# Expert stage of an attention and mixture-of-experts layer: the down result is evicted by ScalarE, and GpSimd adds the old rows

**Profiler page.** The page is one execution under the profiler, slowest core; times in us unless marked ns, Lnnn a source line. Parts: engine busy times, 40 slices in busy tenths (PEclk is TensorE's granted clock), DMA queues, the critical chain, the costliest instruction groups (busy, mean ns, idle before and its releaser), DMA issues. The chain is left out here.

```text
span 3467.6 us, 65876 instructions
## 1 busy us (share of the span) xinstructions
PE 3120.3 (90%) x23334; PEld 2100.3 (61%) x23334; DVE 2632.9 (76%) x4622; ACT 2271.4 (66%) x5009; POOL 829.7 (24%) x930
## 2 busy tenths in 40 slices
PE   6966999999999999999998557999999999999998
PEld 4443434343444343434442247999999999999998
DVE  5426888888888888888884596777767776767675
ACT  2321877787777877777777355666666665656564
POOL 0011111111111111111111003444444444434343
PEclk9985999999999999999999658999999999999999
DMA  7762011111101111111000505555555555555552
GB/s 255 226 211 70 29 50 50 50 50 50 42 30 32 50 50 50 50 50 44 29 30 1 211 21 213 201 211 209 200 218 192 220 190 216 195 214 192 218 191 85
DMA packets 113534, 424.59 MB, mean 122 GB/s; under 512 B 29814, under 2 KB 31872, under 8 KB 82496
## 3 DMA queue, kind: packets, MB, share of 16 engines
q1 hardware_dynamic: 87648, 367.14, 29.6%
q0 software_dynamic: 24992, 52.29, 4.9%
q10 hardware_dynamic: 576, 1.05, 0.1%
HBM read 337.20 MB, written 85.79 MB: 122 GB/s over the span
## 5 line engine op out<-in xcount | busy, mean ns | idle before, releaser
L601 ACT ACTIVATE probs<-scores 128x512 f32<-128x512 f32 (+3 forms) x2560 | 1227.0, 532 | 424.4 <-PE scores L746 374.9
L617 DVE TENSOR_REDUCE maxima<-fill 128x2 f32<-128x1024 f32 x768 | 908.8, 1220 | 102.8 <-PE fill L699 96.8
L1397 PE MATMUL gu<-x_hi,w_hi 128*128 128x256 f32 x2272 | 647.9, 285 | 32.6 <-DVE X L1351 31.1
L746 PE MATMUL scores<-Q,K 50*128 50x512 f32 (+3 forms) x2560 | 597.6, 463 | 73.3 <-ACT probs L601 52.4
L1397 PE MATMUL gu<-x_lo,w_hi 128*128 128x256 f32 x2272 | 645.4, 284 | 0.0
L1397 PE MATMUL gu<-x_hi,w_lo 128*128 128x256 f32 x2272 | 645.2, 284 | 0.0
L746 PEld LDWEIGHTS scores<-Q,K 50*128 50x128 f32 x2560 | 243.9, 186 | 647.4 <-ACT probs L601 612.9
L762 PE MATMUL acc<-probs,V 128*32 128x512 f32 (+3 forms) x5120 | 605.8, 553 | 0.4 <-POOL probs L562 0.4
L1326 DVE TENSOR_TENSOR w_lo<-X,w_hi 128x512 fp32r<-128x512 f32 x852 | 567.7, 681 | 2.1 <-ACT w_hi L1284 1.2
L1284 ACT CAST w_hi<-X 128x512 fp32r<-128x512 f32 x852 | 503.7, 617 | 5.7 <-PEq L874 5.7
L1397 PEld LDWEIGHTS gu<-x_hi,w_hi 128*128 128x128 f32 x2272 | 438.5, 193 | 37.8 <-DVE w_lo L1326 33.2
(11 more groups left out here) (198 smaller groups left out, 3991.1 us busy)
## 6 DMA issues: line engine op xcount, KB each, us to landing
X<-wi_gate_in SPq DMA_DIRECT2D x71, 1024.0 KB, 5.0
X<-wi_up_in SPq DMA_DIRECT2D x71, 1024.0 KB, 7.8
X<-wo_in SPq DMA_DIRECT2D x71, 1024.0 KB, 12.9
qparts<-parts SPq DMA_DIRECT2D x128, 128.0 KB, 2.2
kparts<-parts SPq DMA_DIRECT2D x128, 128.0 KB, 2.3
vstore<-vst SPq DMA_DIRECT2D x16, 1024.0 KB, 4.3
Q<-qparts SPq DMA_DIRECT2D x128, 128.0 KB
K<-kparts SPq DMA_DIRECT2D x128, 128.0 KB
```

The lines of the kernel that those rows point to most:

```text
L601: nc.scalar.activation(probs[:, s % NP, h, c0:CH], scores[:, bank(s * QH + h, par, SB, NS * QH), c0:CH], ACT.Exp, scale=SCALE).then_inc(pr ...
L617: last = nc.vector.tensor_reduce(maxima[:, g, :, hp, t4, part], both, AXX, ALU.max)
L746: last = mm(scores[:, bank(n + a, par, SB, NS * QH), c0:CH], K[r0:r0 + KROWS, par, kt // 4, hp, kt % 4 * P:(kt % 4 + 1) * P], Q[r0:r0 + KR ...
L1397: last = mm(gu[:, f % GU_BUFS, a], w[sw][:, n % 2, a, k, f * P:(f + 1) * P], x[sx][:, k], start=(a == 0 and j == 0), stop=(j == len(todo) ...
```

**Timings so far.**

| what | value |
|---|---|
| runs, us | 3486.38, 3461.42, 3468.22 (median 3468.22) |
| profiled execution's own time / its span, us | 3469.32 / 3467.6 |
| busy share of the span: PE, DVE, ACT, POOL | 90%, 76%, 66%, 24% |
| busy in 2500 to 2600 us: PE, DVE, ACT, POOL | 95.82, 70.14, 62.31, 41.50 us |
| granted TensorE clock in 2500 to 2600 us | 1.00 |
| DMA in 2500 to 2600 us | share 0.57, 216 GB/s |

**Computes.**

```python
for k in range(TOP_K):                       # 2
    eid = top_k_idx[:, k]; ew = top_k_probs[:, k]
    ...
    disp = jnp.zeros((E, capacity, D)).at[eid, pos_c].add(jnp.where(valid[:, None], x_flat, 0.0))
    gate = jax.nn.silu(jnp.einsum('ecd,efd->ecf', disp, wi_gate))
    up = jnp.einsum('ecd,efd->ecf', disp, wi_up)
    expert_out = jnp.einsum('ecf,edf->ecd', gate * up, wo)
    tok_out = expert_out[eid, pos_c]
    out = out + jnp.where(valid[:, None], ew[:, None] * tok_out, 0.0)
```

**Modification.** ScalarE's `put` writes `yp` times the slot weight to `ysb`; GpSimd adds the old rows to `ysb` in SBUF, tile by tile, before it scatters. VectorE's `put` is gone. The slot weights get semaphores of their own, so that ScalarE waits for the weights alone and GpSimd for the old rows. ScalarE's two `put`s stand where VectorE's stood among the weight splits at the unit's end.

```diff
                 def gather_old(n):
                     if n >= 2:
-                        pool.wait_ge(y_put, (n - 1) * UT).then_inc(passed, 1)
+                        pool.wait_ge(y_added, (n - 1) * UT).then_inc(passed, 1)
...
-                            bounds_check=2 * B * S - 1, oob_is_err=False).then_inc(old_in[n % 2], 16)
+                            bounds_check=2 * B * S - 1, oob_is_err=False).then_inc(w_slot_in[n % 2], 16)
...
                 def scatter(n):
-                    pool.wait_ge(y_put, (n + 1) * UT).then_inc(passed, 1)
+                    pool.wait_ge(old_in[n % 2], (n // 2 + 1) * 16 * UT).then_inc(passed, 1)
+                    for t in range(UT):
+                        pool.wait_ge(y_put, n * UT + t + 1)
+                        nc.gpsimd.tensor_tensor(ysb[:, n % 2, t], ysb[:, n % 2, t], old[:, n % 2, t], ALU.add).then_inc(y_added, 1)
+                    pool.wait_ge(y_added, (n + 1) * UT).then_inc(passed, 1)
...
+                def put(n, t):                                   # ScalarE
+                    act.wait_ge(y_ready, n * UT + t + 1)
+                    if t == 0:
+                        act.wait_ge(w_slot_in[n % 2], (n // 2 + 1) * 16 * UT)
+                        at_least(act, y_out[n % 2], (n // 2) * 16 * UT)
+                    nc.scalar.mul(ysb[:, n % 2, t], yp[:, t, 0:D], w_slot[:, n % 2, t, 0:1]).then_inc(y_put, 1)
...
-                    for v, j in after:
+                    for v, j in after[:len(after) // 2]:
                         split_hi(v, j)
+                    put(n, 0)
+                    for v, j in after[len(after) // 2:]:
+                        split_hi(v, j)
+                    put(n, 1)
...
-                def put(n, t):                                   # VectorE
-                    dve.wait_ge(y_ready, n * UT + t + 1)
-                    if t == 0:
-                        dve.wait_ge(old_in[n % 2], (n // 2 + 1) * 32 * UT)
-                        at_least(dve, y_out[n % 2], (n // 2) * 16 * UT)
-                    nc.vector.scalar_tensor_tensor(out=ysb[:, n % 2, t], in0=yp[:, t, 0:D], scalar=w_slot[:, n % 2, t, 0:1],
-                                                   in1=old[:, n % 2, t], op0=ALU.mult, op1=ALU.add).then_inc(y_put, 1)
...
-                    for v, j in after[:len(after) // 2]:
+                    for v, j in after:
                         split_lo(v, j)
-                    put(n, 0)
-                    for v, j in after[len(after) // 2:]:
-                        split_lo(v, j)
-                    put(n, 1)
```

More of the change, by code:

```diff
@@ L1197, in build_experts @@
         old_in = [sem(f"old_in{i}") for i in range(2)]
+        w_slot_in = [sem(f"w_slot_in{i}") for i in range(2)]
+        y_added = sem("e_y_added")
         names = ("w_hi_done", "w_lo_done", "x_turned", "x_hi_done", "x_lo_done", "gu_ready", "silu_done",
@@ L1254, in scatter @@
                 def scatter(n):
-                    pool.wait_ge(y_put, (n + 1) * UT).then_inc(passed, 1)
+                    pool.wait_ge(old_in[n % 2], (n // 2 + 1) * 16 * UT).then_inc(passed, 1)
+                    for t in range(UT):
+                        pool.wait_ge(y_put, n * UT + t + 1).then_inc(passed, 1)
+                        nc.gpsimd.tensor_tensor(ysb[:, n % 2, t], ysb[:, n % 2, t], old[:, n % 2, t], ALU.add).then_inc(y_added, 1)
+                    pool.wait_ge(y_added, (n + 1) * UT).then_inc(passed, 1)
                     for t in range(UT):
```

**Effect.** Change in run time: +1.6%.

The kernel with the change takes 3528.44 us, against 3473.2 us before in the same comparison: the ratio is 1.0164 with a 95% interval of 1.0099 to 1.0229. It is slower, where faster was forecast. The profiled execution's span is 3536.9 us.

What follows compares the result with a forecast made beforehand. GpSimd's DMA loop was taken to bound the expert stage: 3.0 + 10.1 + 5.5 = 18.6 us a unit. Shortening the 3.0 saves 0.7 to 0.9 us over 71 units, taken as 54 us: 3414 us, range 3375 to 3475.

Steps and rivals of the forecast that it cites:

- the loop scatter, gathers, landing, put, scatter: Expert stage: GpSimd's DMA loop sets the unit's 18.6 to 18.7 us, as 3.0 + 10.1 + 5.5 us.
- ScalarE can multiply ahead of the old rows: At the unit's end: ScalarE needs only the weights, the third of four gathers, so multiplies before the old rows arrive.
- TensorE's floor: Expert stage: TensorE alone needs about 17.6 us a unit, 17.8 with unavoidable bubbles.
- the row that was given for it: Profile row of 27 matmuls in 3.50 us, read as about 0.12 us each, with 148 a unit.
- The step that failed: Landing to scatter: two GpSimd adds of 0.4 to 0.7 us, about 0.8 us besides; 1.8 to 2.3 for 3.0.
- the sum: A unit's loop: the shortened stretch plus 10.1 and 5.5 us gives 17.4 to 17.9 us.
- The case for slower: GpSimd's add takes 1.3 us, starts late; stretch 4.0 us, loop 19.6, about 3540 us; slower by over 1%: 0.14.
- The rival by which ScalarE, waiting in its put for the slot weight, delays TensorE: Experiments' rival: ScalarE's hold of 5.5 us in its first put keeps about 20 us a unit; no chance given.

**Why the prediction was wrong.**

The main cause of the outcome is that the two adds went to GpSimd, whose in-order queue is the loop that sets a unit's period in the expert stage: with the adds on VectorE instead, the same kernel takes 142 us less. Three runs show it. With GpSimd's adds alone, the multiply left on VectorE, the kernel took 3525.4 us, 1.5% more than before and level with the whole change. With ScalarE's multiply alone, the adds done on VectorE, it took 3386.6 us, 2.2% less than before. With the adds done twice it took 3662.7 us, 134 us more than the change, 1.9 us a unit for 2.2 us more of adds. A unit's loop has three parts: from the scatter to the last gather issued, the landing of that gather, and from the landing to the next scatter. The third part takes 1.8 us on the mean with ScalarE's multiply alone, where the kernel before had 3.0; GpSimd's adds bring it back to 3.0, so that nothing is saved there. The other two parts grow by 0.9 us a unit (issuing by 0.6, landing by 0.3), which is the loss: the time grew by 55 us, 0.8 us for each of 71 units.

Point by point:

- That the unit is bound by the loop scatter, gathers, landing, put, scatter, and not by TensorE, was right. Leaving out the adds took the period from 20.0 to 17.9 us, and with the adds on VectorE TensorE was busy in 100.00 of 100 us. The period that the prediction had, 18.6 to 18.7 us, is that of the units it read; the mean of the stage is 19.2 us.
- That ScalarE can multiply ahead of the old rows was right in the main: the adds' wait is put down to the gather for 306.3 us and to ScalarE for 45.1 us of 351.5, and with ScalarE's multiply and VectorE's adds the kernel gains 2.2%. That TensorE's floor lies at 17.6 to 17.8 us was right too (838 matmuls in 100 us, 17.7 us for a unit's 148), but it does not follow from the row that was given for it: 3.50 us over 27 matmuls is 0.13 us each, not 0.12, and would make 19.2 us.
- The step that failed is the size of what comes in between the landing and the scatter. The prediction had "1.8 to 2.3 us in place of 3.0" (its own terms, two adds of 0.4 to 0.7 us and 0.8 us, add up to 1.6 to 2.2); measured is a mean of 3.0 us, so nothing of the 3.0 us was saved. The add was estimated at 0.4 to 0.7 us from a one-operand operation of 512 elements in 0.635 us, and takes 1.00 us. Then 0.9 us pass between the end of the second add and the scatter, as they did when VectorE released it: that the releaser is now the same engine saves nothing. 2.0 + 0.9 is already the whole 3.0. This step explains why nothing was gained; that the kernel became slower has another reason, which is told below.
- Why the add is that long: in the last units of the kernel with the change, where VectorE has no work beside it, an add takes 0.73 us. GpSimd's timeline there:

```profile
3505.06 1.00 POOL L1251 DMA_INDIRECT X<-out,dest  x1 [0.30 <-issue]
3507.43 0.73 POOL L1260 TENSOR_TENSOR X<-X 128x256 f32<-128x256 f32 x1 [1.37 <-DMA X<-out,dest]
```

  In the middle of the stage the adds run from 2529.86 to 2531.75, and VectorE's timeline shows the other side of it:

```profile
2530.16 0.99 DVE L1343 TENSOR_TENSOR w_lo<-X,w_hi 128x512 fp32r<-128x512 f32 x1
2531.07 0.41 DVE L1360 TENSOR_TENSOR X<-X,gu 128x256 f32<-128x256 f32 x1
2531.40 0.63 DVE L1352 TENSOR_TENSOR h_lo<-X,h_hi 128x256 fp32r<-128x256 f32 x1
2531.95 0.68 DVE L1343 TENSOR_TENSOR w_lo<-X,w_hi 128x512 fp32r<-128x512 f32 x1
```

  A weight split beside the adds takes 0.99 us and 0.68 us behind them, an `h_lo` 0.63 in place of 0.41, while the product, one of whose operands lies in PSUM, stays at 0.41. So operations with two SBUF operands on the two engines slow each other. The Trainium skill states it so ("SBUF — State Buffer", section "Who interferes with whom"): a VectorE instruction with two SBUF inputs contends with a GpSimd instruction that reads SBUF, and the one that starts second is blocked until the first is done. The trace agrees that both become longer, with these numbers.
- The step that made the kernel slower than before: the sum took the other two parts of the loop as unchanged, 10.1 and 5.5 us, and they grew. On the mean issuing went from 10.5 to 11.2 us and landing from 5.6 to 5.9 us, and with them the period from 19.2 to 20.0 us, since the third part stood still.

  Issuing grew because VectorE's low splits (`w_lo` and `h_lo`, two SBUF operands each) hold up the issue of GpSimd's DMAs. The rows of the last gather's issue, before and with the change: the gather starts at 2515.78 and takes 1.00 us; with the change it starts at 2522.46 and takes 1.47 us. VectorE's timeline at these two moments, before (first) and with the change (second):

```profile
2515.47 0.41 DVE L1335 TENSOR_TENSOR h_lo<-X,h_hi 128x256 fp32r<-128x256 f32 x1
```

```profile
2521.77 1.27 DVE L1343 TENSOR_TENSOR w_lo<-X,w_hi 128x512 fp32r<-128x512 f32 x2
```

  Before, the split that runs when the gather starts has 0.10 us left; with the change it has 0.58 us left, and the issue is 0.47 us longer. This holds throughout: between 2200 and 3400 us none of the 222 issues that began with no low split running took more than 1.04 us, and the 256 that began beside one took 1.22 us on the mean. Before, only 156 of 503 began beside one. None of the 347 others before took more than 1.04 us either, and the six kernels of the experiments show the same limit. The eight issues of a unit together take 8.27 us before and 8.95 us with the change, which is the whole growth of this part. No run was made that moves the splits alone, and why more issues fall beside a split with the change is open.

  The weight load is not the cause of the longer issues. SyncE starts the 3 MB load on a unit's last low split, and with the change that is earlier. SyncE's timeline before (first) and with the change (second):

```profile
2515.71 0.33 SPq L1225 DMA_DIRECT2D X<-wi_gate_in  x1
```

```profile
2521.08 0.33 SPq L1227 DMA_DIRECT2D X<-wi_gate_in  x1
```

  The load starts 0.07 us ahead of the last gather before, and 1.4 us ahead of it with the change. But the 32 issues that came 0.3 to 8 us behind such a start with no low split running took 1.00 us, and with the load started one weight split later the kernel still took 3530.3 us. The 0.3 us of the landing may come from the earlier load, since holding the load back cuts the landing to 2.1 us; no run isolates them.
- The case for slower (an add of 1.3 us, a late put, a stretch of 4.0 us, 3540 us) came near the time by luck and not by its mechanism: the stretch was 3.0 us, the put was rarely what the adds waited for, and it was the other two parts that grew.

The rival by which ScalarE, waiting in its put for the slot weight, delays TensorE has fallen: with ScalarE's put as in the change and only the adds moved to VectorE, the kernel is 2.2% faster than before, and with no put on ScalarE and the adds on GpSimd it is 1.5% slower.

**What to carry to other kernels.**

GpSimd looked free, 24% busy over the whole kernel, but in the expert stage its idle time was waiting inside a loop of its own DMAs, so what is put behind that wait lengthens the loop by nearly its own length (1.9 us for 2.2 us of adds). Before moving work to an idle engine, ask what its idle time waits for and whether the work can start before that wait ends; here the half that could (the multiply) gained 2.2%, and the half that could not (the add) lost that and 1.6% more. Take the add of two SBUF operands from a row of the same kind, beside the load that will run with it: the row of one operand gave 0.4 to 0.7 us where 1.0 was measured. And do not take the rest of the loop as fixed: when work moves, GpSimd's DMA issues can come to start beside VectorE's operations on two SBUF operands, which here cost 0.6 us a unit.

**What the runs showed of the hardware.**

- GpSimd adds 128x256 float32 in 0.73 us alone and in 1.00 us on the mean beside VectorE; VectorE does two such adds in 0.76 us. The Trainium skill ("GPSIMD Engine Reference", section 4.1 Engine selection) tells one to add on VectorE, GpSimd being about half as fast for two inputs. The runs agree: 0.73 against 0.38 us, 1.9 times, and 2.6 times beside VectorE's work.
- A gather of 128 rows lands 1.4 us after its issue where no weights move (1.37 us in the last units), in 2.1 us with the weight load held, and in 5.6 to 5.9 us under a 3 MB load. Holding the load moves the wait to the scatter (4.06 us) and takes little of it away (a period of 19.4 us in place of 20.0).
- From the end of an operation to the start of the indirect DMA that it releases it is 0.9 us on GpSimd, whether VectorE or GpSimd itself ended it.
- Issuing an indirect DMA takes GpSimd 1.0 us. If a VectorE operation with two SBUF operands is running when the issue starts, the issue becomes longer by about what is left of that operation: where a low split had over 0.4 us left, issues with the change took 1.44 us on the mean (98 issues). With none running at its start, no issue with the change took more than 1.04 us (222 issues), nor did those behind the start of a weight load (1.00 us, 32 issues).
